# Local attention of a decoder: weights divided before they are turned, values as the standing operand of the mixing, and a new order of work on four engines

## The diff under test

The exponentials of an item give their row sums through the accumulator output of the activation. VectorE inverts all eight sums at once; it divides the odd heads' weights, and GpSimd divides the even heads', before TensorE turns them. In the mixing the values (64 columns of one head) are the standing operand and the turned weights (128 columns) move, so the output comes out already turned, even heads on partitions 0 to 63 and odd heads on 64 to 127 of bank 6; the turning of the output and its tile are gone, as is the column of ones. All exponentials and row maxima of an item move to the step of item k - 3, after its scores; every engine has a new order. GpSimd now starts the first copy and the first inverse deviation of the gated MLP inside the end of the local attention.

```diff
 
@@ -1109,35 +1109,43 @@
     def gpsimd(self, pool):
         m, s, fields = self.m, self.s, self.m.local
         def step(k, p, on):
-            a = k - 1
-            if on[0]:
-                if isinstance(k, int) and self.previous is not None:
-
-                    pool.wait_ge(*s.added(1 - NG if k < 2 else 0))
-                if not isinstance(k, int) and self.previous is not None:
-                    pool.wait_ge(*s.added(0))
-                pool.wait_ge(*s.x_turned(k - 1))
-                pool.tensor_copy(fields.XS[:, p, :], m.X[:, dyn(k, 1), :].rearrange("p a d -> p (a d)")
-                                 ).then_inc(s.xs_ready.sem, 1)
+            a, b, c = k - 1, k - 2, k - 3
+            if isinstance(k, int) and k == B + 2:
+                self.hand_over(self.following.first_rstd, pool)
+            if on[2]:
+                pool.wait_ge(*s.floored(b + 1))
+                pool.wait_ge(*s.exped(2 * b - 2))
+                pool.tensor_tensor(fields.RN[:, p, :], fields.SS.rearrange("p i h -> p (i h)"),
+                                   m.c("minus_half")[:, 0:2 * LH], ALU.pow).then_inc(s.powered.sem, 1)
+                pool.wait_ge(*s.powered(b + 1))
+                pool.wait_ge(*s.parts_added(b + 1))
+                kn = fields.QN[:, p, 1].rearrange("p (h d) -> p h d", h=LH)
+                pool.tensor_tensor(kn, kn, bcast(fields.RN[:, p, LH:2 * LH], 2, LD),
+                                   ALU.mult).then_inc(s.k_norm.sem, 1)
             if on[1]:
                 pool.wait_ge(*s.q_rot(a + 1))
                 pool.wait_ge(*s.q_turned(a - 1))
                 pool.tensor_tensor(fields.QN[:, 1 - p, 0], fields.T1[:, 0], fields.T2[:, 0],
                                    ALU.add).then_inc(s.q_norm.sem, 1)
+            if on[3]:
+                pool.wait_ge(*s.inverted(c + 1))
+                weights = fields.PR[:, 0].rearrange("p (c s) -> p c s", c=W)
+                pool.tensor_tensor(weights, weights, bcast(m.rs[:, 0:W], 2, S), ALU.mult).then_inc(s.scaled.sem, 1)
+            if on[0]:
+                if self.previous is not None:
+
+                    pool.wait_ge(*s.added(1 - NG if isinstance(k, int) and k < G else 0))
+                pool.wait_ge(*s.x_turned(k - 1))
+                pool.tensor_copy(fields.XS[:, p, :], m.X[:, dyn(k, 1), :].rearrange("p a d -> p (a d)")
+                                 ).then_inc(s.xs_ready.sem, 1)
+            if on[1]:
                 pool.wait_ge(*s.k_rot(a + 1))
                 pool.wait_ge(*s.k_turned(a - 1))
                 pool.tensor_tensor(fields.QN[:, 1 - p, 1], fields.T1[:, 1], fields.T2[:, 1],
                                    ALU.add).then_inc(s.parts_added.sem, 1)
-                pool.wait_ge(*s.floored(a + 1))
-                pool.wait_ge(*s.exped(2 * a - 2))
-                pool.tensor_tensor(fields.RN[:, 1 - p, :], fields.SS.rearrange("p i h -> p (i h)"),
-                                   m.c("minus_half")[:, 0:2 * LH], ALU.pow).then_inc(s.powered.sem, 1)
-                pool.wait_ge(*s.powered(a + 1))
-                pool.wait_ge(*s.parts_added(a + 1))
-                kn = fields.QN[:, 1 - p, 1].rearrange("p (h d) -> p h d", h=LH)
-                pool.tensor_tensor(kn, kn, bcast(fields.RN[:, 1 - p, LH:2 * LH], 2, LD),
-                                   ALU.mult).then_inc(s.k_norm.sem, 1)
-        pipeline(pool, B, 2, step)
+            if isinstance(k, int) and k == B:
+                self.hand_over(self.following.first_copy, pool)
+        pipeline(pool, B, 4, step)
 
     def tensor(self, pe):
         m, s, fields = self.m, self.s, self.m.local
@@ -1148,16 +1156,9 @@
 
         def turn_probs(u):
             for c in range(W):
-                last = pe.transpose(m.ps[6 - 2 * u][:, c * S:(c + 1) * S], fields.PR[:, u, c * S:(c + 1) * S],
+                last = pe.transpose(m.ps[6 + u][:, c * S:(c + 1) * S], fields.PR[:, u, c * S:(c + 1) * S],
                                     m.c("ident"))
             last.then_inc(s.turned.sem, 1)
-
-        def mix(q, u):
-            for c in range(W):
-                last = pe.matmul(m.ps[7 if u == 0 else 2][:, c * (LD + 1):(c + 1) * (LD + 1)],
-                                 fields.PT[:, u, c * S:(c + 1) * S], fields.V[:, q, 2 * c + u, :],
-                                 start=True, stop=True)
-            last.then_inc(s.mixed.sem, 1)
 
         def step(k, p, on):
             a, b, c, e, q = k - 1, k - 2, k - 3, k - 4, 1 - p
@@ -1165,6 +1166,17 @@
                 pe.wait_ge(*s.ht_ready(k))
                 pe.wait_ge(*s.q_rot(a))
                 project_to(0, 0, q, s.q_done)
+                pe.wait_ge(*s.k_rot(a))
+                project_to(1, 1, q, s.k_done)
+            if on[4]:
+                pe.wait_ge(*s.v_ready(e + 1))
+                pe.wait_ge(*s.pt_ready(2 * e + 2))
+                for i in range(W):
+                    for w in range(2):
+                        last = pe.matmul(m.ps[6][64 * w:64 * w + 64, i * S:(i + 1) * S], fields.V[:, p, 2 * i + w, :],
+                                         fields.PT[:, w, i * S:(i + 1) * S], start=True, stop=True,
+                                         skip_group_check=True)
+                last.then_inc(s.mixed.sem, 1)
             if on[2]:
                 pe.wait_ge(*s.q_norm(b + 1))
                 pe.wait_ge(*s.added(k - 4))
@@ -1172,54 +1184,34 @@
                     last = pe.transpose(m.ps[3][:, i * S:(i + 1) * S], fields.QN[:, p, 0, i * S:(i + 1) * S],
                                         m.c("ident"))
                 last.then_inc(s.q_turned.sem, 1)
-            if on[3]:
-                pe.wait_ge(*s.exped(2 * c + 1))
-                pe.wait_ge(*s.pt_ready(2 * c - 1))
-                turn_probs(0)
-            if on[1]:
-                pe.wait_ge(*s.k_rot(a))
-                project_to(1, 1, q, s.k_done)
             if isinstance(k, int) and k == 2:
 
                 pe.wait_ge(*s.added(0))
             if on[2]:
                 pe.wait_ge(*s.k_norm(b + 1))
-                pe.wait_ge(*s.divided(2 * c - 1))
+                pe.wait_ge(*s.pt_ready(2 * e + 1))
                 for i in range(4):
                     last = pe.transpose(m.ps[7][:, i * S:(i + 1) * S], fields.QN[:, p, 1, i * S:(i + 1) * S],
                                         m.c("ident"))
                 last.then_inc(s.k_turned.sem, 1)
+                pe.wait_ge(*s.v_ready(b))
+                project_to(2, 2, p, s.v_done)
             if on[3]:
-                pe.wait_ge(*s.exped(2 * c + 2))
+                pe.wait_ge(*s.divided(c + 1))
+                if on[2]:
+                    pe.wait_ge(*s.k_ready(b + 1))
                 turn_probs(1)
             if on[0]:
                 pe.wait_ge(*s.xs_ready(k + 1))
                 pe.wait_ge(*s.q_rot(k))
                 pe.transpose(m.ps[0][:, 0:S], fields.XS[:, p, :], m.c("ident")).then_inc(s.x_turned.sem, 1)
-            if on[2]:
-                pe.wait_ge(*s.v_ready(b))
-                pe.wait_ge(*s.divided(2 * c))
-                project_to(2, 2, p, s.v_done)
             if on[3]:
-                pe.wait_ge(*s.v_ready(c + 1))
-                pe.wait_ge(*s.pt_ready(2 * c + 1))
-                pe.wait_ge(*s.divided(2 * c - 1))
-                if on[2]:
-                    pe.wait_ge(*s.k_ready(b + 1))
-                mix(q, 0)
-            if on[4]:
-                pe.wait_ge(*s.divided(2 * e + 2))
-                pe.wait_ge(*s.added(e))
-                if on[2]:
-                    pe.wait_ge(*s.q_ready(b + 1))
-                for i in range(4):
-                    last = pe.transpose(m.ps[3][:, i * S:(i + 1) * S], fields.ON[:, i * S:(i + 1) * S],
-                                        m.c("ident"))
-                last.then_inc(s.on_turned.sem, 1)
+                pe.wait_ge(*s.scaled(c + 1))
+                pe.wait_ge(*s.ot_ready(e + 1))
+                turn_probs(0)
             if on[2]:
                 pe.wait_ge(*s.q_ready(b + 1))
                 pe.wait_ge(*s.k_ready(b + 1))
-                pe.wait_ge(*s.pt_ready(2 * b))
                 pe.wait_ge(*s.exped(2 * b))
                 for w in range(2):
                     pe.matmul(m.ps[4 + w][:, :], m.ident_bf[:, :], bcast(m.band_bf[:, :], 1, W),
@@ -1231,14 +1223,9 @@
                                          fields.KT[rows, i, :], start=False, stop=i == W - 1,
                                          skip_group_check=True)
                 last.then_inc(s.scored.sem, 1)
-            if on[3]:
-                pe.wait_ge(*s.pt_ready(2 * c + 2))
-                if on[2]:
-                    pe.wait_ge(*s.v_ready(b + 1))
-                pe.wait_ge(*s.divided(2 * c))
-                mix(q, 1)
             if on[4]:
                 pe.wait_ge(*s.ot_ready(e + 1))
+                pe.wait_ge(*s.added(e))
                 for i in range(4):
                     last = pe.matmul(m.ps[3][:, 0:D], fields.OT[:, i * S:(i + 1) * S], wo[:, i * D:(i + 1) * D],
```

(136 more changed lines are left out.)

## The program it belongs to

```python
h = shift_token(x)
q, k, v = jnp.split(h @ wqkv, 3, axis=-1)
q, k, v = (to_heads(q), to_heads(k), to_heads(v))
q = l2norm(q) * qs
k = l2norm(k) * ksc
q, k = rotary_xpos(q, k)
...
sim = jnp.einsum('bhwid,bhwjd->bhwij', bq, bk)
sim = jnp.where(mask, -jnp.finfo(sim.dtype).max, sim)
attn = jax.nn.softmax(sim, axis=-1)
out = jnp.einsum('bhwij,bhwjd->bhwid', attn, bv)
...
x = x + o @ wo
h = shift_token(x)
...
h = h @ w1 + b1
a, g = jnp.split(h, 2, axis=-1)
x = x + (a * jax.nn.gelu(g, approximate=False)) @ w2 + b2
```

## Where the time went without the edit

| | |
|---|---|
| time, median of 3 runs | 2954.86 us (2948.78 to 2960.17) |
| the profiled execution: its time, its span | 2964.32 us, 2962.5 us |
| TensorE matmul busy | 2487.6 us (84%) |
| VectorE busy | 2058.6 us (69%) |
| GpSimd busy | 1822.9 us (62%) |
| ScalarE busy | 1733.1 us (59%) |
| mean granted TensorE clock | 0.931 |
| local attention, first and last projection | 456.4 to 1202.0 us, with the first gated MLP between |

### One profiled run, no edit

One profiled execution on the slowest core, in us unless ns is written; L12 is line 12 of the kernel. 1 busy time (PEld: TensorE's weight loads), 2 busy tenths in 40 slices (PEclk: granted clock), 3 DMA queues, 4 the chain that ended last, 5 costly groups with the idle time before them and its releaser, 6 DMA issues. The chain is left out here.

```text
span 2962.5 us, 70730 instructions
## 1 busy us (share of the span) xinstructions
PE 2487.6 (84%) x21920; PEld 1720.6 (58%) x21920; DVE 2058.6 (69%) x5105; ACT 1733.1 (59%) x3462; POOL 1822.9 (62%) x2178
## 2 busy tenths in 40 slices
PE   6879977999888999877899846589689888988983
PEld 4545644666656666543577644366466656656662
DVE  4765656777657777657677688577858767776876
ACT  4654556777527777421566562467367656746754
POOL 4744646666417666326988576476658657765764
PEclk9988998999999999989999967799899999999997
DMA  4221210000000000000000000022012102202201
GB/s 163 90 74 57 78 35 1 0 0 0 1 0 1 0 0 0 1 17 0 1 0 0 14 15 2 22 89 70 17 52 95 50 22 87 88 1 74 94 13 29
DMA packets 101694, 100.21 MB, mean 34 GB/s; under 512 B 10193, under 2 KB 98577, under 8 KB 100881
## 3 DMA queue, kind: packets, MB, share of 16 engines
q1 hardware_dynamic: 101520, 98.04, 10.1%
HBM read 17.06 MB, written 2.10 MB: 6 GB/s over the span
## 5 line engine op out<-in xcount | busy, mean ns | idle before, releaser
L715 DVE TENSOR_REDUCE small<-banks 128x8 f32<-128x1024 f32 x384 | 465.7, 1218 | 161.1 <-PE banks L594 157.4
L567 POOL CAST blocks<-stack 32x512 fp32r<-32x512 f32 x768 | 474.5, 618 | 73.2 <-PE banks L608 16.5
L670 ACT ACTIVATE ring<-banks 128x1024 f32<-128x1024 f32 x384 | 393.2, 1024 | 146.7 <-PE banks L608 139.6
L1053 POOL TENSOR_TENSOR small<-small,C 128x4 f32<-128x4 f32 (+1 forms) x128 | 157.6, 1231 | 375.3 <-DVE small L1016 370.9
L608 PE MATMUL banks<-blocks,stack 128*128 128x512 f32 x768 | 310.4, 483 | 21.9 <-ACT ring L670 11.1
L1264 ACT ACTIVATE arena<-banks,arena 128x128 f32<-128x128 f32 x512 | 191.7, 461 | 130.3 <-DVE arena L1344 130.3
L650 PE MATMUL banks<-ring 128*32 128x128 f32 x6144 | 215.2, 282 | 3.5 <-ACT ring L687 1.6
L650 PEld LDWEIGHTS banks<-ring 128*32 128x32 f32 x6144 | 162.2, 112 | 76.5 <-issue 45.0
L1146 PE MATMUL banks<-W,arena 128*128 128x512 f32 x384 | 200.2, 604 | 2.6 <-ACT arena L1299 2.6
L1133 POOL TENSOR_TENSOR arena<-arena,C 128x16 f32<-128x16 f32 x64 | 185.9, 2905 | 12.9 <-DVE arena L1370 12.5
L530 POOL TENSOR_TENSOR arena<-arena,ring 128x256 f32<-128x256 f32 x192 | 140.0, 735 | 84.1 <-PE banks L608 43.1
(11 more groups left out here) (283 smaller groups left out, 6619.9 us busy)
## 6 DMA issues: line engine op xcount, KB each, us to landing
stack<-ring SPq DMA_DIRECT2D x384, 128.0 KB, 2.1
stack<-arena SPq DMA_DIRECT2D x192, 128.0 KB, 2.1
W<-experts SPq DMA_DIRECT2D x4, 1220.0 KB, 5.6
W<-weights SPq DMA_DIRECT2D x1, 4422.0 KB, 16.2
ring<-ctx_t SPq DMA_DIRECT2D x16, 256.0 KB, 2.8
blocks<-small SPq DMA_DIRECT2D x192, 16.0 KB
X<-x SPq DMA_DIRECT2D x4, 512.0 KB, 6.4
out<-X SPq DMA_DIRECT2D x8, 256.0 KB, 2.3
```

Source lines behind the costliest of these rows:

```text
L567: pool.tensor_copy(m.QB[rows, t.par, :, j, :], m.Qd[rows, t.slot, :, t.half].bitcast(F32)).then_inc(s.blocked.sem, 1)
L670: act.activation(m.PTS[:, (2 * t.at + u) % 3], m.banks[:, 4:6, :], ACT.Exp, scale=scale).then_inc(s.exped.sem, 1)
L715: dve.tensor_reduce(m.mxs[:, t.par, 2 * u:2 * u + 2, :], m.banks[:, 2 * u:2 * u + 2, :].rearrange("p j (r s) -> p j r s", r=NU), AXX, ALU. ...
L1053: pool.tensor_tensor(m.rv[:, p, 0:n], m.ve[:, p, 0:n], m.c("minus_half")[:, 0:n], ALU.pow).then_inc(s.rstd.sem, 1)
```

## Timing with the edit

Run time went up by 2.5%.

The changed kernel takes 3029.36 us, the kernel before 2955.19 us: 74 us more, a ratio of 1.0247 with a 95% interval of 1.022 to 1.0273. The profiled execution took 3021.42 us with a span of 3019.6 us. The added time lies in the local attention. From the first projection to the last output projection it took 760.6 us before (456.4 to 1217.0 us) and 831.2 us after (451.2 to 1282.4 us), 70.6 us more. From the first to the last score of each layer, 2 x 31 intervals, the two layers took 616.8 us before and 679.7 us after: 62.9 of those 70.6 us lie in the items, the rest at the layers' edges. The two profiled spans differ by only 57.1 us (2962.5 and 3019.6 us), so outside the local attention the execution after was 13.5 us shorter, 5.2 us of it ahead of the first projection, where the two kernels do the same. No run shows why; the 74 us compare medians of four executions.

What follows compares the result with a forecast made beforehand. A loop through TensorE and ScalarE was to bound: 9.65 us plus the accumulated sums, likeliest about 10.4 us an item, 64 x 0.4 = 26 us more, less one or two for the gated MLP. Forecast 2980 us, range 2915 to 3045.

Steps and rivals of the forecast that it cites:

- TensorE stops bounding: Local attention: TensorE's work falls to 8.7 to 9.5 us an item, so it should no longer set the pace.
- A loop through TensorE and ScalarE bounds instead: Local attention item: output projection, squares, exponentials, copies, turnings and scores in a chain of 9.65 us, accumulated sums unpriced.
- the last term: End of that loop: two turnings, x turning, band and scores, forecast at 2.07 + 0.60 us.
- The readouts: Each exponential also gives out its sum: estimated 0.05 to 0.15 us each, adding 0.4 to 1.2 us an item.
- DVE and GpSimd fit beside it: Local attention: row maxima and divisions lie in DVE's and GpSimd's slack, so they add nothing to the loop.
- the sum: Likeliest local attention item: about 10.4 us, 0.4 more than before; 9.65 us without any price for the accumulated sums.
- the earlier start of the gated MLP on GpSimd: Gated MLP's copy and scales start earlier on GpSimd, giving back one or two microseconds.

## Looking back

### Why the prediction had the direction right and the size wrong

The prediction was 2980 us, 25 us more than before, as the likeliest case; the change cost 74 us.

**The main cause, measured.** The eight readouts of the accumulated sums stand on the loop that sets the item, and they lengthen TensorE's wait until its clock drops. With the readouts alone taken out of the changed kernel it took 2956.6 us instead of 3029.4, the time of the kernel before (2957.3 us, ratio 0.9995, interval 0.9983 to 1.0007). That is the whole loss of 73 us. The main cause is thus the price of the readouts, which the prediction had; what it lacked is in the steps below. About 18 us of the loss are the clock: with TensorE's wait filled by repeated projections, and nothing else changed, the kernel took 3011.5 us, the granted clock stayed at 1.00, and the items of 12.0 to 12.4 us were gone. The rest are the ordinary items, 10.6 and 10.9 us instead of 10.02, and the layers' edges.

**TensorE stops bounding: right.** The prediction had TensorE's work fall to 8.7 to 9.5 us an item. In a window of 10.5 us at full clock it is busy 8.52 us, which makes 8.7 us in an item of 10.74, and in the same stretch of 100 us 81.2 instead of 96.9 us. The sixteen half-width passes of the mixing took 1.09 us together; before, the eight matmuls of the mixing took 2 x 0.94 us. The trace agrees here with the Trainium skill, "TensorE: Matmul & The Clock Gate", section "Part 3: Packing small matmuls — row/col tiling", by which matmuls on different column groups of the array run side by side.

**A loop through TensorE and ScalarE bounds instead: right up to the last exponential.** It forecast 2.08 us from the output projection to the squares, measured 2.13; 0.50 to the first exponential, measured 0.50; 2.75 us for eight exponentials and 0.4 to 1.2 us for their readouts, measured 2.74 and 0.74; and 1.65 us from there to the turning of the weights, measured 1.65 (614.23 to 615.88). Only the last term was off: from the turning of the odd weights to the next output projection it forecast 2.67 us, measured 3.09. That the ordinary item does not depend on TensorE's work is shown by the filled wait, which left it at 10.6 and 10.9 us.

**The readouts: right, though no row of before had their price.** The estimate was 0.05 to 0.15 us each, about 0.8 in the likeliest item. Measured are 0.43 us from exponential to exponential with a readout and 0.34 without, 0.09 each.

**"DVE and GpSimd fit beside it": the step that failed.** It put the two engines at nothing in the loop, since their work would lie in slack. GpSimd's division took 1.55 us, where its multiplication of the same size by the norms had taken 1.04 us in the kernel before. The copy of the next input stands behind it, TensorE turns x only after that copy, and the even weights, the scores and the next output projection stand behind x. So behind the exponentials the loop closes over VectorE's inversion and GpSimd, not over ScalarE's copies: with the squares of k moved behind the K copy the time stayed at 3028.6 us, and with GpSimd's copy put ahead of its division it fell to 2998.4 us, the ordinary items from 10.62 and 10.86 to 10.42 and 10.53 us. The ordinary item became 10.74 us in the mean where the sum had 10.4; that is 64 x 0.34 = 22 us, of which moving the copy gave back 64 x 0.27 = 17 us. The kernel without the readouts says the same: its sum was 9.65 us, and its items take 10.02. That the division of 1.04 us would have fitted is an estimate: the copy ends 0.57 or 0.75 us after TensorE starts on the odd weights, with 0.5 us less it would end at 0.07 or 0.25, and TensorE can turn x no sooner than 0.49 us after that start (the kernel with the copy moved). No run tried it.

**The clock: left out, the second miss.** The prediction has no term for it; its rows were taken at a granted clock of 1.00, with TensorE busy 96.9 of 100 us. After the change TensorE waits 1.98 us in each item and 0.15 us more in every second, and in every third or fourth item the clock falls for a while from 2.4 to 1.2 GHz (a mean of 0.57 in one stretch of 4 us); the scores then take 2.08 instead of 1.16 us, and the item 1.5 us more. The Trainium skill, "TensorE: Matmul & The Clock Gate", section "What's actually happening", says that the default state is throttled and that activity releases the throttle. The trace agrees in the direction: with the wait filled the clock was 1.00 where it had been 0.97. The count of such items closes the sum: 14 x 1.5 = 21 us by the trace, 18 us by the filled wait.

**The sum.** 26 us were forecast for the items, 22 us come from the longer GpSimd branch and about 20 us from the clock. They make 68 us if all 64 items count alike; the items at a layer's ends are shorter, and score to score the two layers took 62.9 us more. Another 7.7 us lie at the edges of the layers (70.6 less 62.9 us in the profiled executions), which the prediction had at one or two microseconds saved. From the last score to the last output projection it is 18.0 us where it was 13.0, and from the last score of the first layer to the first of the second 120.3 where it was 116.5; ahead of the first score 1.2 us went. What the earlier start of the gated MLP on GpSimd gave back was not tried. So the excess of 49 us over the forecast is the GpSimd branch, the clock and the edges, each within a few microseconds; the copy moved and the wait filled gave back 31 and 18 us, but they may overlap, since moving the copy also took 6 of the 14 long items away.

**Why less work bought nothing even without the readouts.** That kernel still takes 10.02 us an item, the pace that TensorE alone set before. TensorE has over 1 us less to do, and waits 1.26 us of each item for the K copy and 0.15 us of every second for GpSimd's copy: the new order turned the saved work into a wait.

### What to carry to other kernels

When work leaves the bounding engine, sum the next loop step by step with every engine on it, including what merely stands behind a long instruction in an in-order queue. Price each instruction on that loop beside what runs at the same time, not from a row where it ran alone. And when TensorE begins to wait in every item of a steady stretch, look for clock drops: here they came where it waited 1.98 us in items of 10.6 to 10.9 us and not where it waited 1.26 us in items of 10.0, and filling the wait was worth 18 us.

### What the runs showed of the hardware

- An accumulator output of ScalarE is a second instruction. Its row is 0.20 to 0.24 us long, but it adds only 0.09 us to the spacing of 128x128 exponentials (0.34 to 0.43 us), since it overlaps its neighbours.
- GpSimd's product of two SBUF operands, 128x512 in fp32, took 1.55 us while VectorE's of the same kind ran (0.69 us, begun 0.04 us earlier), and 1.04 us when it was made to wait for it; VectorE's stayed at 0.69. The Trainium skill, "SBUF — State Buffer", section "SBUF: two separate sides", says that of a VectorE operation with two SBUF inputs and a GpSimd operation that reads SBUF the one that starts first gets the shared pair of ports for the whole instruction, and that the other fully blocks. The rows agree that VectorE, which began first, lost nothing; the 0.5 us that GpSimd lost is less than the 0.65 us that were left of VectorE's row, so by these rows it was not held up for all of it.
- Adding 1.7 us of matmuls per item to a TensorE that was busy 81.2 of 100 us raised the mean clock of the stretch from 0.97 to 1.00 and made the kernel 18 us faster.
